# A graph convolution on one core: order and shape of the adjacency loads

**Profile.** The page is one execution under the profiler, slowest core; times in us unless marked ns, Lnnn a source line. Parts: engine busy times, 40 slices in busy tenths (PEclk is TensorE's granted clock), DMA queues, the critical chain, the costliest instruction groups (busy, mean ns, idle before and its releaser), DMA issues. The chain is left out here.

```text
span 1377.1 us, 12645 instructions
## 1 busy us (share of the span) xinstructions
PE 979.8 (71%) x2305; PEld 432.6 (31%) x2305; DVE 655.4 (48%) x982; ACT 735.5 (53%) x2470; POOL 129.4 (9%) x343
## 2 busy tenths in 40 slices
PE   0014054755858788698787867977859999989987
PEld 0001021322323333243333323423324444444443
DVE  0303314363343654666555535545646566675630
ACT  6877887877878887787685445556520000000001
POOL 0101101011010110110110101001001000000001
PEclk9956576878779899899998988988979999999999
DMA  9999999999999999998999698999989999999951
GB/s 276 335 316 272 297 278 295 336 316 261 307 283 289 335 338 290 255 309 228 287 312 229 157 224 193 228 221 208 222 219 256 259 301 290 285 307 285 279 134 54
DMA packets 251359, 363.79 MB, mean 264 GB/s; under 512 B 27920, under 2 KB 107920, under 8 KB 251280
## 3 DMA queue, kind: packets, MB, share of 16 engines
q1 hardware_dynamic: 134928, 185.72, 50.8%
q10 hardware_dynamic: 116352, 177.26, 47.2%
HBM read 358.68 MB, written 4.19 MB: 263 GB/s over the span
## 5 line engine op out<-in xcount | busy, mean ns | idle before, releaser
L711 PE MATMUL acc<-pool,S 128*128 128x512 f32 x2048 | 959.2, 631 | 252.7 <-DVE pool L615 213.1
L615 DVE STREAM_TRANSPOSE pool<-raw 128x512 f32<-128x512 f32 (+3 forms) x760 | 615.5, 866 | 532.0 <-POOL raw L512 219.3
L569 ACT ACTIVATE junk<-raw 128x512 bf16<-128x512 f32 (+3 forms) x1164 | 657.9, 566 | 283.7 <-DMA raw<-adj 172.9
L711 PEld LDWEIGHTS acc<-pool,S 128*128 128x128 f32 x2048 | 412.0, 204 | 777.8 <-issue 737.1
L569 ACT ACTIVATION_READ_ACCUMULATOR junk<-raw 128x1 f32 x1164 | 217.1, 186 | 0.0
L589 ACT ACTIVATE fin<-aux,factor 128x128 f32<-128x128 f32 x64 | 18.3, 368 | 340.7 <-PE aux L732 233.6
L512 POOL TENSOR_TENSOR raw<-raw,ident 128x32 f32<-128x32 f32 x256 | 56.2, 251 | 620.6 <-DMA raw<-adj 620.6
L722 PE MATMUL fold<-near_sum,same_row 128*32 128x4 f32 x128 | 4.1, 189 | 115.6 <-DVE near_sum L654 115.6
L722 PEld LDWEIGHTS fold<-near_sum,same_row 128*32 128x32 f32 x128 | 2.7, 117 | 128.1 <-DVE near_sum L654 125.1
L528 POOL TENSOR_TENSOR factor<-degree,minus_half 128x4 f32<-128x4 f32 x16 | 16.3, 1018 | 229.9 <-DVE degree L660 162.3
L732 PE MATMUL aux<-wT,total 128*128 128x128 f32 x128 | 20.7, 313 | 20.1 <-DVE total L681 14.2
(11 more groups left out here) (20 smaller groups left out, 25.4 us busy)
## 6 DMA issues: line engine op xcount, KB each, us to landing
raw<-adj SPq DMA_DIRECT2D x560, 256.0 KB, 8.8
raw<-adj ACTq DMA_DIRECT2D x560, 256.0 KB, 9.5
raw<-adj SPq DMA_DIRECT2D x72, 192.0 KB, 7.8
raw<-adj ACTq DMA_DIRECT2D x72, 192.0 KB, 9.1
raw<-adj SPq DMA_DIRECT2D x72, 128.0 KB, 6.0
raw<-adj ACTq DMA_DIRECT2D x72, 128.0 KB, 6.8
raw<-adj SPq DMA_DIRECT2D x72, 64.0 KB, 4.1
raw<-adj ACTq DMA_DIRECT2D x72, 64.0 KB, 4.6
```

The lines of the kernel that those rows point to most:

```text
L569: nc.scalar.activation(junk[:, sums % 2, 0:run.width * P], rows_of(n)[:, u], ACT.Copy, accum_out=to).then_inc(act_summed, 1)
L615: last = nc.vector.transpose(to, of)
L711: last = nc.tensor.matmul(acc[s["bank"]][:], S[:, j, t, :], pool_t[:, SUB * home + t].rearrange("p m r -> p (m r)"), start=k == s["begin"] ...
```

**Starting point.**

- device time, median of 3: 1377.26 us (1370.93 to 1379.19)
- profiled execution: time, span: 1378.94 us, 1377.1 us
- mean granted TensorE clock: 0.874
- busy: PE, DVE, ACT, POOL: 979.8 us (71%), 655.4 (48%), 735.5 (53%), 129.4 (9%)
- DMA: 363.79 MB, mean 264 GB/s
- PE busy from 0 to 200 us: 46.6 us
- PE busy from 200 to 600 us: 273.4 us
- PE busy from 600 to 1100 us: 404.5 us
- PE busy from 1100 us to the end: 255.4 us

**Task.**

```python
def reference(x, adj, W):          # x 8192 x 128, adj 8192 x 8192, W 128 x 128, all float32
    h = maximum(layernorm(x, axis=-1), 0)
    A = adj + eye(8192)
    d = sum(A, axis=1) ** -0.5
    return x + relu((d[:, None] * A * d[None, :]) @ (h @ W.T))
```

**Patch.** Far blocks of a strip become one run, loaded as whole rows: one DMA of all 128 partitions from SP alone, with up to 12 blocks (6 KB) in one piece. They are summed in pieces of up to 1024 elements, and the sums are spread to quadrants before the fold. Columns of the lower part are grouped by three (0-2, 3-5, 6-8, 9-11) in place of four, so a lower run is 3 blocks wide; band runs and second loads are up to 4 wide. `EARLY` becomes true: lower runs of any later strip, and second loads, may be taken as soon as the factors of all their columns are known, ahead of the strip's own far and band runs, as long as TensorE has under 32 units (8 blocks of 4) waiting. There are 13 pool buffers in place of 14 and 7 accumulators in place of 6; VectorE helps with sums when more than 1 load waits, in place of 3; the host's estimates of durations change. The store's x rows are fetched by another rule, and some small tiles share memory.

```diff
-RUN = 4
+STARTS = (0, 3, 6, 9, 12)
+WIDTH = 4
 BAND = 3
 RAW = 5
-POOL = 14
-NACC = 6
-EARLY = False
-BACKLOG = 20
-HELP = 3
-
-
-US_PER_MB = {1: 4.2, 2: 3.5, 3: 3.2, 4: 3.0}
-US_LAND = 2.0
-US_BLOCK = 3.45
-US_FOLD, US_MIX, US_DEGREE, US_SCALE = 0.9, 0.9, 0.4, 2.4
-US_FETCH_LAG = 1.0
+POOL = 13
+NACC = 7
+EARLY = True
+BACKLOG = 32
+HELP = 1
+PIECE = 1024
...
+        if kept:
+            self.parts = list(range(NQ))
+            self.elements = SUB * width * P
+            self.splits = SUB
+        else:
+            together = 4 if width <= 4 else 2 if width <= 8 else 1
+            self.parts = [(a, q, together) for a in range(NQ) for q in range(0, NQ, together)]
+            self.elements = together * width * P
+            self.splits = -(-self.elements // PIECE)
...
-            split = g // RUN * RUN
-            lower.append([Run(g, a, RUN, True, True) for a in range(0, split, RUN)])
-            band.append([Run(g, a, min(RUN, last_kept[g] + 1 - a), True, True)
-                         for a in range(split, last_kept[g] + 1, RUN)])
-            beyond = range(last_kept[g] + 1, G, RUN)
-            far.append([Run(g, a, min(RUN, G - a), False, True) for a in beyond])
-            again.append([Run(g, a, min(RUN, G - a), True, False) for a in beyond])
+            split = max(a for a in STARTS if a <= g)
+            lower.append([Run(g, a, b - a, True, True) for a, b in zip(STARTS, STARTS[1:]) if b <= split])
+            band.append([Run(g, a, min(WIDTH, last_kept[g] + 1 - a), True, True)
+                         for a in range(split, last_kept[g] + 1, WIDTH)])
+            beyond = last_kept[g] + 1
+            far.append([Run(g, beyond, G - beyond, False, True)] if beyond < G else [])
+            again.append([Run(g, a, min(WIDTH, G - a), True, False) for a in range(beyond, G, WIDTH)])
...
+                        put(max([t - 4.0] + [at + 0.01 for at in stored_at[-2:-1]]), "again_x", arg)
                         put(act, "add", arg)
-                        put(act + 4.0, "store", arg)
...
+    adj_rows = adj.rearrange("(a g p) (q e) -> g a p q e", a=NQ, g=G, p=P, q=NQ)
...
-        far_sums = sb("far_sums", [P, KEEP, NQ * max(plan.far_runs), SUB])
+        near_slots = max(plan.near_runs) + 1
+        near_flat = sb("near_sums", [P, KEEP * near_slots * M])
+        near_sums = near_flat[:].rearrange("p (k n m) -> p k n m", k=KEEP, n=near_slots)
+        spent_sums = near_flat[:, 0:SUB * D].rearrange("p (t d) -> p t d", t=SUB)
+        far_sums = sb("far_sums", [P, 2, NQ, max(plan.far_slots)])
         near_sum = sb("near_sum", [P, M])
-        far_sum = sb("far_sum", [P, SUB])
+        far_sum = sb("far_sum", [P, NQ])
+        in_quadrant = sb("in_quadrant", [P, SUB])
...
-        junk = sb("junk", [P, 2, RUN * P], BF16)
+
+        junk = (total[:].bitcast(BF16), fin[:].rearrange("p t d -> p (t d)").bitcast(BF16))
...
-                a, c = (part, q) if run.kept else (q, part)
-                to = raw[n % RAW][Q * q:Q * (q + 1), 0:SUB * run.width * P].rearrange("r (u e) -> r u e", u=SUB)
-                eng.dma_start(to, adj_v[run.strip, a, c][:, :, first:past]).then_inc(raw_in[n % RAW], 16)
+                to = raw[n % RAW][Q * q:Q * (q + 1), 0:run.elements].rearrange("r (u e) -> r u e", u=SUB)
+                eng.dma_start(to, adj_v[run.strip, part, q][:, :, first:past]).then_inc(raw_in[n % RAW], 16)
+
+        def load_rows(eng, n):
+            run, part = loads[n]
+            a, q, together = part
+            first, past = run.first * P, (run.first + run.width) * P
+            to = raw[n % RAW][:, 0:run.elements].rearrange("p (q e) -> p q e", q=together)
+            eng.dma_start(to, adj_rows[run.strip, a][:, q:q + together, first:past]).then_inc(raw_in[n % RAW], 16 * NQ)
...
-                    load_quadrants(sp, e[1], (0, 1))
+                    if loads[e[1]][0].kept:
+                        load_quadrants(sp, e[1], (0, 1))
+                    else:
+                        load_rows(sp, e[1])
...
-                if e[0] == "fetch":
+                if e[0] == "fetch" and loads[e[1]][0].kept:
...
-                    if run.kept:
-                        to = near_sums[:, run.strip % KEEP, run.number, SUB * part + u:SUB * part + u + 1]
-                    else:
-                        to = far_sums[:, run.strip % KEEP, NQ * run.number + part, u:u + 1]
-                    nc.scalar.activation(junk[:, sums % 2, 0:run.width * P], rows_of(n)[:, u], ACT.Copy,
-                                         accum_out=to).then_inc(act_summed, 1)
...
+                    slots = plan.near_runs[g]
+                    if plan.far_slots[g]:
+                        nc.vector.tensor_reduce(far_sum[:], far_sums[:, g % 2, :, 0:plan.far_slots[g]], AXX,
+                                                ALU.add).then_inc(far_sum_ready, 1)
+                        dve.wait_ge(far_sum_ready, g + 1)
+                        nc.vector.tensor_tensor(
+                            out=near_sums[:, g % KEEP, slots, :].rearrange("p (a u) -> p a u", u=SUB),
+                            in0=far_sum[:].unsqueeze(2).broadcast_to([P, NQ, SUB]),
+                            in1=in_quadrant[:].unsqueeze(1).broadcast_to([P, NQ, SUB]),
+                            op=ALU.mult).then_inc(far_spread, 1)
+                        dve.wait_ge(far_spread, g + 1)
+                        slots += 1
```

More of the change, by code:

```diff
@@ L16 @@
 M = B // Q
-RUN = 4
+STARTS = (0, 3, 6, 9, 12)
+WIDTH = 4
 BAND = 3
 RAW = 5
-POOL = 14
-NACC = 6
-EARLY = False
-BACKLOG = 20
-HELP = 3
-US_PER_MB = {1: 4.2, 2: 3.5, 3: 3.2, 4: 3.0}
-US_LAND = 2.0
-US_BLOCK = 3.45
-US_FOLD, US_MIX, US_DEGREE, US_SCALE = 0.9, 0.9, 0.4, 2.4
-US_FETCH_LAG = 1.0
+POOL = 13
[4 more added lines that the diff above has]
+PIECE = 1024
+US_LAND = 2.5
+US_BLOCK = 3.5
+US_ISSUE = 0.75
+US_FOLD, US_MIX, US_DEGREE, US_SCALE = 1.6, 0.9, 0.4, 2.4
+US_MIX_LAG = 1.0
 class Run:
@@ L41, in __init__, with us @@
         self.number = None
+        if kept:
[7 more added lines that the diff above has]
+            self.splits = -(-self.elements // PIECE)
+    def us(self):
+        packet = 4 * P * self.width
+        return 1.06 * P * 4 * self.elements / packet * (packet / 27200 + 0.018) / 16
 class Plan:
@@ L51, in __init__ @@
         for g in range(G):
-            split = g // RUN * RUN
-            lower.append([Run(g, a, RUN, True, True) for a in range(0, split, RUN)])
-            band.append([Run(g, a, min(RUN, last_kept[g] + 1 - a), True, True)
-                         for a in range(split, last_kept[g] + 1, RUN)])
-            beyond = range(last_kept[g] + 1, G, RUN)
-            far.append([Run(g, a, min(RUN, G - a), False, True) for a in beyond])
-            again.append([Run(g, a, min(RUN, G - a), True, False) for a in beyond])
+            split = max(a for a in STARTS if a <= g)
[5 more added lines that the diff above has]
+            again.append([Run(g, a, min(WIDTH, G - a), True, False) for a in range(beyond, G, WIDTH)])
         self.near_runs = [len(lower[g]) + len(band[g]) for g in range(G)]
-        self.far_runs = [len(far[g]) for g in range(G)]
+        self.far_slots = [sum(len(r.parts) // NQ * r.splits for r in far[g]) for g in range(G)]
         for g in range(G):
@@ L63, in __init__ @@
                 r.number = k
-            for k, r in enumerate(far[g]):
-                r.number = k
-        self.has_again = [bool(again[g]) for g in range(G)]
         again = [r for g in range(G) for r in again[g]]
         rows_left = [G] * G
-        sums_left = [NQ * (len(lower[g]) + len(band[g]) + len(far[g])) for g in range(G)]
+        sums_left = [sum(len(r.parts) for r in lower[g] + band[g] + far[g]) for g in range(G)]
         self.loads = []
@@ L106, in end_session @@
             s = holder.pop(i)
-            s["end"] = len(self.blocks) - 1
             if not rows_left[i]:
@@ L145, in __init__ @@
                 if self.loads[n][0].summed:
-                    to_sum.append([n, SUB])
+                    to_sum.append([n, self.loads[n][0].splits])
             if dma <= t and raw_busy[len(self.loads) % RAW] is None:
@@ L151, in __init__ @@
                         g += 1
[L152 to L155, removed]
+                    if len(hidden_at) < min(g + 1, G) and not (hidden_at and (not hidden_at[-1] or hidden_at[-1] > t)):
+                        put(t, "x", len(hidden_at))
+                        dve_jobs.append((t + 12, 2.2, "normalise", len(hidden_at)))
+                        hidden_at.append(None)
                         dma += 1.2
@@ L174, in __init__ @@
                     n = len(self.loads)
-                    fetched_at = max(fetched_at, raw_free_at[n % RAW] + US_FETCH_LAG, dma - 5.0)
+                    fetched_at = max(fetched_at, raw_free_at[n % RAW])
                     put(fetched_at, "fetch", n)
-                    dma = max(dma, t - step) + US_PER_MB[run.width] * run.width / 4
+                    dma = max(dma, t - step) + run.us()
```

(72 more changed lines are left out.)

27 lines of the change are left out of this document (10 added, 17 removed).

**Estimate beforehand.** It took TensorE's idle time as the main bound: of 222 us idle from 200 to 1100 us about 140 go, 1377 - 140 = 1237 us, with DMA as second bound needing 306 GB/s. Range 1175 to 1300 us.

**Outcome.** The edit saved 6.5% of the run time.

The changed kernel takes 1289.15 us (median of 4 runs, 1277.11 to 1292.72) against 1376.77 us before: a ratio of 0.935, 95% interval 0.929 to 0.942, that is 88 us less. The profiled execution took 1292.72 us with a span of 1290.9 us and a mean granted clock of 0.890.

What follows compares the result with a forecast made beforehand.

Steps and rivals of the forecast that it cites:

- a term that it had set to nothing: Far and three-wide loads: longer packets for 78 of 334 blocks and shorter ones for about 100 were taken as cancelling.
- early fetches take 140 of these 222 us: TensorE, 200 to 1100 us: lower runs fetched once their three columns are known remove about 140 of 222 us idle.
- longer pieces of the far loads and shorter ones of three-wide runs cancel: DMA packets: whole rows lengthen them for 78 of 334 blocks, three-wide runs shorten about 100; no net effect assumed.
- 215 GB/s later, when the multiply buffers are full of blocks waiting for their factors: DMA before the change: 300 GB/s early, mostly blocks only summed; 215 later, with multiply buffers full of waiting blocks.
- ScalarE's fewer, longer sums: ScalarE: fewer, longer sums (566 ns plus 186 each for up to 512 elements), no far-block issues; no separate saving given.
- DMA sets the second bound: DMA: 364 MB less some 6, in 1237 - 68 us, need 306 GB/s; at 290 GB/s the end is near 1300.
- the two sums: Whole kernel: TensorE's idle time gives 1377 - 140 = 1237 us; DMA at 290 GB/s ends near 1300.
- The 1180 us: Fast case for DMA: far loads at the 335 GB/s of the best slices put the end near 1180 us.
- the first 200 us and the last 278 us stay: TensorE at start and end: idle time of 153 us in the first 200 and 22 in the last 278 remains.
- The way to slower: Mispredicted fixed order, one far-load queue and three-wide runs hold DMA at 260 GB/s, with accumulator stalls: about 1410 us; slower 0.04.

**Why the prediction was right in its direction and range, and where its reasons were off.**

The prediction was 1237 us with a range of 1175 to 1300; the kernel took 1289 us, 88 us less than before where 140 were forecast. The main cause of the gain is faster transfer of the far blocks: 82 MB that are only summed now come as whole rows at up to some 415 GB/s where quarters of runs moved at about 345. With the old far loads put back alone the kernel took 1328.6 us, which loses 49 of the 88 us (by the ratio); putting back the shorter sums alone lost nothing (1288.6 us). With whole rows as nearly the only change it took 1316.6 us (4.0% less than before), with early fetches as nearly the only change 1351.8 us (1.3% less). The range was hit partly by luck: early fetches in runs of three columns without whole rows, which is the gain that the prediction counted on, end at 1328.6 us, outside the range. The rest came from a term that it had set to nothing. Point by point:

- That TensorE idles between 200 and 1100 us for lack of usable blocks, and that early fetches take 140 of these 222 us: right in kind, mis-sized. The idle time there fell to 154 us, by 68 us, and not by early fetches alone. Taking only the early fetches out of the changed kernel left 175 us idle there and a time of 1320.8 us, so they are worth 2.8% or 38 us in place of 140. What the term left out is that a lower run fetched early pushes back the sums of the next strips. TensorE is full from 200 to 300 us, but the fourth strip's factor starts at 331 us instead of 240; when the first group of columns is used up, TensorE waits for the next three strips, and from 300 to 500 us it is idle for 65 us (200 less 59.51 and 75.64).
- That longer pieces of the far loads and shorter ones of three-wide runs cancel: this step failed, and it hid the larger part. Whole rows lifted the first 200 us from 301 to 352 GB/s and, with early fetches in both kernels, brought the fourth strip's factor from 370 to 331 us and the last from 1111 to 1077. Three-wide runs move at about 295 GB/s, but four-wide ones were no fast alternative: fetched early (groups 0-3 and 4-7) they moved at 274 GB/s from 345 to 400 us, and groups of four were slower (0.958 of the time before instead of 0.935). Without early fetches threes gained nothing: 0.963 with threes, 0.960 with fours, the latter with the old buffer counts too.
- That DMA moves "215 GB/s later, when the multiply buffers are full of blocks waiting for their factors": a full pool was not the whole reason. In the kernel before, from 800 to 900 us, SP did wait 81 us for raw buffers to be transposed, but the DMA share stood at 1.00 and most slices at 205 to 240 GB/s. The four-wide loads were slow while they moved, as they were in slices of the changed kernel with groups of four columns. Why is open.
- ScalarE's fewer, longer sums: these gave nothing that could be measured. With far sums in pieces of up to 512 elements again, VectorE taking over some, the kernel took 1288.6 us.
- That DMA sets the second bound, and that at 290 GB/s the end is near 1300: right, and it was the nearer of the two sums. The mean came to 282 GB/s, thin tail included. With half of the bytes the kernel took 1168.7 us, with half of the products 1248.8 us: halving the bytes saved three times as much (though the products' busy time fell by 38% only). The 1180 us that the prediction gave for far loads at 335 GB/s does not follow from its numbers: 82 MB at 335 in place of 306 GB/s are 23 us, and all bytes at 335 would end near 1140.
- That the first 200 us and the last 278 us stay: nearly, with 153 to 141 us idle at the start and 23 to 28 at the end. The end even lost a little: loads of `adj` stand in SP's queue behind the stores' waits. Issuing those from GpSimd gave 1278.2 us, a gain within the uncertainty.
- The way to slower, one queue for far loads holding DMA at 260 GB/s, did not occur: SP alone drove some 415 GB/s of far loads. This agrees with the Trainium skill, page "DMA: Bandwidth & Descriptors", section "Issuing engines are not separate DMA queues", which says that DMAs of all issuing engines run on the same 16 DMA engines.

Two things stay open. One is how the gain of whole rows divides: with rows in 2 KB pieces the far loads still ran at 385 GB/s, but the kernel took 1319.7 us, and had gaps of its own: ScalarE's fixed order made it wait 8 us for the first strip's features, and SP up to 11 us for ScalarE's sums. The other is what holds the first three strips now: with half of the bytes their factors came only 4 us sooner (147 us in place of 151), so the transfer no longer sets the pace there.

**What to carry to other kernels.**

When work is fetched ahead of its turn, count what it displaces: bringing products forward delayed the sums that make later products usable, and TensorE's idle time came back 100 us later. Data that is only read through once need not be loaded in the layout that the rest of the kernel needs; here whole rows for it were worth 3.5 to 4%. To learn which of two busy engines sets the pace, halve the work of each in turn at a fixed order of instructions, and read the answer stage by stage; the busy shares did not tell it.

**What the runs showed of the hardware that was not expected.**

The DMA share is no sign of the rate: it stood at 1.00 with 215 and with 263 GB/s, at 1.09 with 293 and at 1.05 with 353, and fell to 0.53 with half of the bytes at 163 GB/s. Rates went with the kind of load for far blocks: some 415 GB/s for 704 KB loads of all 128 partitions in pieces of 5.5 KB, 385 in pieces of 2 KB, and about 345 for four DMAs of 32 partitions with mostly 2 KB pieces. For blocks that are kept, the rate did not follow the piece: four DMAs of 32 partitions moved at about 350 GB/s in one stretch and at 205 to 240 in slices of others with 2 KB pieces, and at about 295 with 1.5 KB. The Trainium skill, page "DMA: Bandwidth & Descriptors", section "Where 436 GB/s comes from", says that the HBM side, at about 358 GB/s, binds loads from HBM; in this case slices of 433 GB/s were read with one core at work, so the measurement decides, and that 358 did not bind here.
